# The first stage of a dynamic blur and convolution kernel: paired halves, and weight sums by a product with ones

## The chip, the cores and the metric

The kernel runs on the 8 cores of one Trainium2 chip; each core takes one of the 8 images and nothing is exchanged. The metric is the device time in microseconds of the slowest core, and the median over runs.

## The reference

Per image x (64 channels, 256 x 256), in fp32:

```
h   = relu(x . w1 + b1)                      # 64 -> 32 channels, per pixel
ks  = relu(h . w2 + b2) * 20 + 1             # one width per pixel
wgt = exp(-g / (2 (ks/3)^2)), g = u^2 + v^2 over 9 x 9; wgt /= sum(wgt)
e   = x + sum over the 81 taps of wgt[tap] * shifted x
e   = (e - mean) / sqrt(var + 1e-5)          # per channel, over the image
```

The second part takes e as its x: spatial filters (a 1x1 convolution to 9 values per pixel, normalised over the 9) times channel filters (from the pooled image by a two-layer network, normalised), both applied as a 3 x 3 product and sum, a leaky relu, a dense 3 x 3 convolution with 64 channels, its bias, and e added.

## The kernel before

The image is cut into an upper and a lower half of 128 rows; the 128 partitions hold the 64 channels of both. The first stage (blur) walks over 16 bands of 8 rows (`NBAND`), each in 4 column groups of 64 columns (`NQ`), so 64 column groups `m`; each has two units, `g = 8n + u`, one for each half (`s = u % 2`). The second stage (filters, products, convolution) goes by pairs of rows, 65 steps.

The stage 1 work of a unit: the width of each of its pixels is spread over 128 partitions by products with a selecting matrix (`spread_a`, L379: width parts in bf16, high, middle and low, so that the sum is exact); a vector operation multiplies the table of squared distances `g_neg` by it (`argument`, L802 on VectorE; three units of a band on GpSimd, L1124, which need ScalarE's copy L567); ScalarE takes the exponential (`weights`, L573); and `blur` (L415) multiplies windows of the image, transposed by the host and loaded as `xt`, by these 128 x 1024 weights. A window has 16 rows and 8 columns, so 128 partitions: 64 from band n and 64 from band n + 1. The weights lie there in two blocks (`k`) for each group of 8 columns. There are 9 products (`NJ`) in a unit, 7 of 128 columns and 2 of 64; each is fp32, which TensorE does as two instructions. The result of half s goes to PSUM partitions 64s to 64s + 63 of `low_ps`, so its product uses 64 columns of the array.

The weights' sum: in the pixel's own layout GpSimd multiplies the 81 taps by the width (L1116) for 20 of 32 values, ScalarE takes the exponential (L554), VectorE sums (L780); for the other 12 (`VA`) ScalarE exponentiates and accumulates (`weight_sums`, L547). VectorE takes the reciprocal, splits it in three bf16 parts (`split`, L756 to L765) as it does the width, TensorE turns it (`turn_parts`, L367), VectorE keeps it (L794), `spread_r` (L394) spreads it to both halves, ScalarE copies it out (`keep_r`, L560) and VectorE multiplies the blur by it (`normalised_blur`, L811). GpSimd adds the image (`enhance`, L1135), VectorE takes statistics (L817).

The width comes from the hidden layer two bands ahead: `hidden` (L358, fp32, weights of 128 columns), `hidden_max` (L731), `hidden_weigh` (GpSimd, L1106), `hidden_sum` (L739).

Every engine runs its own list in order; `band_steps` of each is the order written out by hand. SyncE loads the image rows of band n + 4 (`load_x`, L302, 1 MB) at the start of band n, and after each column group the window tiles of band n + 2 (`load_xt`, L307), which overwrite those of band n. The blur of band n waits for both band n's and band n + 1's tiles. PSUM has 8 banks: `abc_ps` 3, `low_ps` 2, `rs_ps` 1, hidden 1, turned parts 1.

Of the kernel before, what the change touches and what calls it, by code (L numbers as in the profile page):

```python
# [46 lines left out]
VA = 12  # L47
VP = 10
NP = (NV - VA) // VP
FIRST_HIDDEN = {0: 8, 1: 9, 2: 10, 3: 11, 4: 12, 6: 13}  # L50
SUM_SLOTS = 6
NBAND_BUF = 4
NABC = 3
POOL_UNITS = (1, 3, 7)
# [27 lines left out]
def _columns(*sizes):  # L82
    at, table = 0, {}
    for name, n in sizes:
# [5 lines left out]
L0_COLS, L0_N = _columns(("graw", 256), ("g81", TAPS0))  # L90
MLP_COLS, MLP_N = _columns(("w1", 2 * HID), ("w2", 2 * HID), ("b1", 2 * HID), ("b2", 1))
L1_COLS, L1_N = _columns(("ws", FR), ("bconv", 1), ("mb1", MID), ("mb2", TAPS), ("std", TAPS), ("mlp1", MID),
                         ("mlp2", TAPS * MID), ("pair", 256), ("wconv", CTAPS * 128))
BITS_COLS, BITS_N = _columns(("sel_a", NV), ("ident", 128))
# [12 lines left out]
def build(nc, x, xt, mlp, l0_const, l1_const, bits, sel_sf, bs, out):  # L107
    with ExitStack() as ctx:
# [14 lines left out]
        ones_row = sb("ones_row", [1, 128])  # L123
        stats = sb("stats", [128, NM, 6])
# [3 lines left out]
        g81_neg = l0c[:, L0_COLS["g81"]]  # L128
# [19 lines left out]
        eps_c, scratch_c = columns(89, 1), columns(90, 1)  # L148
# [5 lines left out]
        def carve(n):  # L154
# [6 lines left out]
        band_f = carve(NBAND_BUF * 1024)  # L161
        band = band_f.rearrange("p (n g k o) -> p n g k o", n=NBAND_BUF, g=NG, k=2)
        x_last = carve(XB)
        a_sb = carve(512)
        r_sb = carve(2 * 512).rearrange("p (n f) -> p n f", n=2)
        blurred = carve(2 * 512).rearrange("p (n f) -> p n f", n=2)
        hm = carve(2 * 256).rearrange("p (n f) -> p n f", n=2)
        taps = carve(2 * VP * TAPS0).rearrange("p (n v w) -> p n v w", n=2, v=VP)
        junk = carve(2 * TAPS0).rearrange("p (n w) -> p n w", n=2)
        a_st = carve(2 * 2 * 64)[0:AROWS, :].bitcast(BF16).rearrange("p (n k o) -> p n k o", n=2, k=2)  # L170
        a_parts = carve(96).bitcast(BF16).rearrange("p (k g v) -> p k g v", k=2, g=GROUPS)
        ksum, ka, kb, a_pix, s_pix, r_pix = (carve(NV) for _ in range(6))
        res_pix = [carve(NV) for _ in range(2)]
# [19 lines left out]
        h_ps, abc_ps, rs_ps, low_ps = banks[0], banks[2:5], banks[7], banks[5:7]  # L193
        first_h_ps = [banks[0], banks[7], banks[5], banks[6]]
        turned_a = [banks[1][:, 64 * k:64 * k + 64].bitcast(BF16)[0:AROWS] for k in range(2)]
# [10 lines left out]
            sem(n) for n in ("mlp_in", "l0c_in", "bits_in", "l1c_in", "halo_in"))  # L206
        nb1_done, g_done, setup_l1, borders, ones_done = (
            sem(n) for n in ("nb1_done", "g_done", "setup_l1", "borders", "ones_done"))
        a_kept, arg_pool = sem("a_kept"), sem("arg_pool")
        h_ready, hmax_done, hw_done, ksum_done = (sem(n) for n in ("h_ready", "hmax_done", "hw_done", "ksum_done"))  # L210
        k1_done, k2_done, ksq_done, a_ready = (sem(n) for n in ("k1_done", "k2_done", "ksq_done", "a_ready"))
        taparg_done, tapexp_done, s_ready, s_act, r_ready = (
            sem(n) for n in ("taparg_done", "tapexp_done", "s_ready", "s_act", "r_ready"))
        hi_done, res_done, mid_done, parts_done, parts_turned, stack_done = (
            [sem(f"{n}{k}") for k in range(2)]
            for n in ("hi_done", "res_done", "mid_done", "parts_done", "parts_turned", "stack_done"))
        abc_ready, arg_done, exp_done, bands_done = (
            sem(n) for n in ("abc_ready", "arg_done", "exp_done", "bands_done"))
        rs_ready, rs_done, blur_done, e_done, stats_done = (
            sem(n) for n in ("rs_ready", "rs_done", "blur_done", "e_done", "stats_done"))  # L220
# [34 lines left out]
        def hidden_bank(n, q):  # L255

            return h_ps if n > 1 else first_h_ps[q] if n == 0 else first_h_ps[q % 2]

        def on_pool(g):

            return g >= UB and g % UB in POOL_UNITS

        def pool_units(g):

            return sum(on_pool(i) for i in range(g))

        def argued(g):

            return (arg_pool, pool_units(g) + 1) if on_pool(g) else (arg_done, g + 1 - pool_units(g))

        def abc_read(g):

            return (a_kept, pool_units(g) + 1) if on_pool(g) else argued(g)

        def hidden_at(g):

            m = FIRST_HIDDEN.get(g) if g < UB else 2 * NQ + 2 + g // 2 if g % 2 == 0 else None
            return None if m is None or m >= NM else divmod(m, NQ)
# [21 lines left out]
        def _(sp):  # L300
# [45 lines left out]
        def _(pe):  # L346
            def hidden(n, q):

                m = NQ * n + q
# [4 lines left out]
                if n:  # L354
                    pe.wait_ge(hmax_done, m if n > 1 else m - 1)
                for t in range(NT):
                    c0 = 512 * q + 128 * t
                    mm = pe.matmul(hidden_bank(n, q)[:, 64 * t:64 * t + 64], band_input(n)[:, c0:c0 + 128], w1_sb,  # L358
                                   start=True, stop=True)
                mm.then_inc(h_ready, 1)  # L360

            def turn_parts(n, k):

                pe.wait_ge(parts_done[k], n + 1)
                if n + k:
                    pe.wait_ge(stack_done[1 - k], n + k)
# [120 lines left out]
            for q in range(NQ):  # L487
                hidden(0, q)
# [869 lines left out]
```

## Time and profile before

| | us |
|---|---|
| median of 3 runs | 1018.56 (1016.73 to 1020.35) |
| profiled execution, its own time | 1017.32 |
| span of the profiled execution, slowest core | 1015.5 (all cores 1006.2 to 1015.5) |
| TensorE busy | 967.5 (95%) |
| VectorE busy | 877.2 (86%) |
| GpSimd busy | 801.6 (79%) |
| ScalarE busy | 649.1 (64%) |

Busy times are of the whole span and hold both stages. A row of the timeline or of the groups names the line, the engine (PE is TensorE's products, PEld its weight loads, DVE VectorE, ACT ScalarE, POOL GpSimd, SPq SyncE's queue), the operation, the tiles out<-in, and a count. The profile is of one execution on its slowest core, core 2, and its times count from the start of the span.

### The profile page before, as it was taken

How to read it: one execution, taken by the hardware profiler on the slowest of the kernel's cores; microseconds unless marked ns; L12 is line 12 of the kernel's file. 1: busy time of each engine (PE TensorE's matmuls, PEld its weight loads, DVE VectorE, ACT ScalarE, POOL GpSimd, SP SyncE). 2: the span in 40 equal slices, each digit the busy share in tenths (PEclk: the TensorE clock that was granted, in tenths of full speed). 3: DMA queues.
4: the chain of work that ended last, by engine and by line, in shares of the span. 5: the costliest groups of instructions: out<-in, count | busy, mean ns of one | idle time of the engine just before them, and what ended most of it. 6: DMA issues, size and time to landing. Idle time of an engine off the chain costs nothing.

```text
span 1015.5 us, 18569 instructions; the slowest of 8 cores (1006.2 to 1015.5 us)
## 1 busy us (share of the span) xinstructions
PE 967.5 (95%) x6142; PEld 633.4 (62%) x6142; DVE 877.2 (86%) x1610; ACT 649.1 (64%) x1606; POOL 801.6 (79%) x740
## 2 busy tenths in 40 slices
PE   4999999999999999499999999999999999999996
PEld 4888888888888878345455555555555555554542
DVE  3699999999999987688999999999899999999993
ACT  1667777777776776246666667666666667655553
POOL 3367777777777776378988889988888889988895
PEclk9999999999999999559999999999999999999999
DMA  8423223222331111000111111111111111111112
GB/s 209 141 85 96 86 85 94 88 86 89 104 111 50 50 49 35 10 1 18 25 32 32 32 32 32 32 32 27 27 32 32 32 31 33 32 32 26 28 32 52
DMA packets 19498, 54.57 MB, mean 54 GB/s; under 512 B 3678, under 2 KB 4190, under 8 KB 17482
## 3 DMA queue, kind: packets, MB, share of 16 engines
q1 hardware_dynamic: 19114, 53.11, 19.2%
q8 instruction: 49, 0.80, 0.3%
q14 instruction: 47, 0.39, 0.1%
q10 hardware_dynamic: 288, 0.27, 0.1%
HBM read 36.33 MB, written 16.78 MB: 52 GB/s over the span
## 4 chain that ended last, share of the span: by engine, by line
POOL 31%; issue 30%; PE 17%; DVE 12%; ACT 8%; DMA 1%; POOLq 0%; SPq 0%; DVEq 0%
POOL work L1184 19%; PE bank L415 9%; POOL work L1190 7%; PE bank L358 4%; ACT work L547 3%; DVE work L765 3%; ACT work L573 2%; POOL work L1164 2%; POOL work L1158 2%; DVE work L746 2%; PE bank L379 2%; DMA image<-in_x 1%; ACT work L554 1%; DVE work L811 1%; POOL work L1173 1%
## 5 line engine op out<-in xcount | busy, mean ns | idle before, releaser
L480 PE MATMUL bank<-work,l1c 128*128 128x512 f32 x768 | 398.8, 602 | 0.7 <-ACT work L639 0.7
L927 DVE TENSOR_TENSOR work<-bank,image 128x512 f32<-128x512 f32 x520 | 349.1, 683 | 54.4 <-PE bank L465 53.1
L1184 POOL TENSOR_TENSOR work<-work 128x512 f32<-128x512 f32 x260 | 327.7, 1271 | 57.8 <-DVE work L927 57.8
L415 PE MATMUL bank<-work 128*64 128x128 f32 (+1 forms) x2304 | 269.4, 268 | 0.7 <-DVE work L811 0.7
L415 PEld LDWEIGHTS bank<-work 128*64 128x64 f32 x2304 | 230.6, 138 | 18.1 <-issue 1.5
L465 PE MATMUL bank<-work,sel_sf 108*128 108x512 bf16 x585 | 197.7, 393 | 2.2 <-DVE work L927 1.1
L480 PEld LDWEIGHTS bank<-work,l1c 128*128 128x128 f32 x768 | 142.2, 192 | 59.4 <-issue 27.1
L573 ACT ACTIVATE work<-work 128x1024 f32<-128x1024 f32 x128 | 134.3, 1049 | 52.2 <-DVE work L802 50.3
L465 PEld LDWEIGHTS bank<-work,sel_sf 108*128 108x128 bf16 x585 | 57.8, 99 | 149.4 <-DVE work L927 74.3
L1124 POOL TENSOR_TENSOR work<-l0c,work 128x1024 f32<-128x1024 f32 x45 | 106.2, 2361 | 30.8 <-PE bank L415 28.9
L650 ACT ACTIVATE work<-bank,l1c 64x256 f32<-64x256 f32 x256 | 119.1, 465 | 11.3 <-PE bank L480 9.0
L601 ACT ACTIVATE work<-work 128x8 f32<-128x8 f32 x65 | 13.5, 208 | 150.4 <-DVE work L900 150.4
L639 ACT ACTIVATE work<-work 64x256 f32<-64x256 f32 x258 | 106.5, 413 | 4.1 <-DVE work L944 1.8
L1135 POOL TENSOR_TENSOR image<-image,work 128x512 f32<-128x512 f32 x60 | 76.6, 1276 | 40.2 <-DVE work L811 40.2
L802 DVE TENSOR_TENSOR work<-l0c,bank 128x1024 f32<-128x1024 f32 x83 | 99.2, 1198 | 5.2 <-PE bank L415 4.5
L936 DVE TENSOR_TENSOR bank<-bank,work 128x512 f32<-128x512 f32 x130 | 89.5, 689 | 0.1
L1173 POOL TENSOR_TENSOR work<-work 128x512 f32<-128x512 f32 x65 | 82.6, 1271 | 5.1
L1106 POOL TENSOR_TENSOR work<-work,mlpc 128x256 f32<-128x256 f32 x64 | 46.7, 729 | 48.7 <-DVE work L731 48.7
L358 PE MATMUL bank<-mlpc,image 128*128 128x64 f32 x480 | 71.5, 299 | 13.4 <-DMA mlpc<-in_mlp 6.7
L1190 POOL TENSOR_TENSOR work<-work,image 128x512 f32<-128x512 f32 x64 | 75.5, 1180 | 7.3 <-ACT work L650 7.3
L358 PEld LDWEIGHTS bank<-mlpc,image 128*128 128x128 f32 x480 | 64.6, 210 | 17.2 <-DMA mlpc<-in_mlp 6.7
L445 PE MATMUL bank<-l1c,image 128*128 128x18 f32 x520 | 74.3, 277 | 0.0
(116 smaller groups left out, 1242.5 us busy)
## 6 DMA issues: line engine op xcount, KB each, us to landing
out<-work SPq DMA_DIRECT2D x128, 128.0 KB, 2.4
image<-in_x SPq DMA_DIRECT2D x14, 1024.0 KB, 6.5
work<-in_xt SPq DMA_DIRECT2D x51, 256.0 KB, 3.4
work<-in_xt SPq DMA_DIRECT2D x17, 288.0 KB, 3.9
image<-in_x SPq DMA_DIRECT2D x4, 256.0 KB, 6.9
work<-in_x SPq DMA_DIRECT2D x1, 1024.0 KB, 5.3
l1c<-in_l_const SPq DMA_DIRECT2D x1, 596.5 KB
image<-image SPq DMA_DIRECT2D x2, 128.0 KB, 2.5
```

Source lines behind the costliest of these rows:

```text
L358: mm = pe.matmul(hidden_bank(n, q)[:, 64 * t:64 * t + 64], band_input(n)[:, c0:c0 + 128], w1_sb, start=True, stop=True)
L415: mm = pe.matmul(low_ps[m % 2][C * s:C * s + C, out_lo:out_hi], xt_sb[:, NG * q + j, s, :], moving[:, lo:hi], start=(j == 0), stop=(j == N ...
L465: pe.matmul(spread_ps[t % 3][:, :], sel_sf_sb[:, t, :], sf_st[:, k % 2, :], start=True, stop=True).then_inc(spread_ready, 1)
L480: mm = pe.matmul(conv_ps[k % 2][:, :], wconv_sb[:, t, :], y1[:, (k - 1 + pair) % YSLOTS, :, dx:dx + W], start=(t == 0), stop=(t == CTAPS - 1))
L573: act.activation(t, t, ACT.Exp).then_inc(exp_done, 1)
L639: op = act.activation(y1[C * r:C * r + C, k % YSLOTS, s, 1:1 + W], summed[C * s:C * s + C, k % 2, W * r:W * r + W], ACT.Prelu, alpha=0.1)
L650: op = act.activation(stage[C * s:C * s + C, (k - 1) % 2, W * r:W * r + W], conv_ps[k % 2][C * r:C * r + C, W * s:W * s + W], ACT.Identity ...
L802: dve.tensor_tensor(band[:, g % NBAND_BUF], g_neg[:, g // UB % 2].unsqueeze(1).to_broadcast([128, NG, 2, 64]), a.unsqueeze(2).to_broadcast ...
L927: dve.tensor_tensor(dst.rearrange("p (r w) -> p r w", w=W), spread_ps[t % 3][:, :].rearrange("p (r w) -> p r w", w=W), E[:, r0:r0 + 2, dx: ...
L1124: pool.tensor_tensor(band[:, g % NBAND_BUF], g_neg[:, g // UB % 2].unsqueeze(1).to_broadcast([128, NG, 2, 64]), a_sb.rearrange("p (g o) -> ...
L1184: pool.tensor_tensor(acc, products[0], products[1], ALU.add).then_inc(suma_done, 1)
L1190: pool.tensor_tensor(rows_out, rows_out, E[:, 2 * k:2 * k + 2, 1:1 + W], ALU.add).then_inc(out_done, 1)
```

## The change

- The work goes by column group, both units together (`pair_step` in place of `band_steps`). In `blur` the products of the two halves alternate, block by block. `band` holds three pairs of weights in place of four units.
- The sum of the weights is a product: `weight_sums` multiplies a 128 x 64 matrix of ones by the unit's own weights, blocks k = 0 and 1 accumulated, 512 columns in fp32, into the half's partitions of `sum_ps`. ScalarE makes 1/sum of it as exp(-ln(sum)) (`sum_inverse`), one operation each on 128 x 512. The taps, their sums, the reciprocal's split, turn and spread, and `keep_r` are gone.
- VectorE forms every argument from PSUM; GpSimd's share and ScalarE's copy for it are gone.
- The width: ScalarE does relu and square (with the factor 20 and the 1 folded in), VectorE the reciprocal, ScalarE and GpSimd the split.
- The hidden layer runs 12 column groups ahead, its buffer lies in the place of the convolution's weights, which are loaded at the end of the stage. Bands 0 to 2 of the hidden layer are done before the first blur.
- SyncE issues the loads of image rows of all bands at the start, ahead of all window tiles from band 2 on.
- ScalarE loads its table sets by name, one ahead of the stage and one behind.

The four `pair_step` below are TensorE's, ScalarE's, VectorE's and GpSimd's, in this order; the removed functions stand in the kernel above.

```diff
-NBAND_BUF = 4
+PAIR_BUF = 3
 NABC = 3
-POOL_UNITS = (1, 3, 7)
+FIRST_PAIRS = 12
...
-            sp.dma_start(l1c[:, :], l1_const).then_inc(l1c_in, 16)
+            sp.dma_start(l1c[:, 0:WCONV_AT], l1_const[:, 0:WCONV_AT]).then_inc(l1c_in, 16)
             sp.dma_start(bs_row[:, :], bs).then_inc(l1c_in, 16)
             sp.dma_start(sel_sf_all[:, :].bitcast(U16), sel_sf).then_inc(l1c_in, 16)
+            for n in range(4, NBAND):
+                load_x(n)
             for n in range(NBAND - 1):
-                if n + 4 < NBAND:
-                    load_x(n + 4)
                 for q in range(NQ):
-                    sp.wait_ge(bands_done, UB * n + 2 * q + 2)
+                    sp.wait_ge(low_ready, NQ * n + q + 1)
                     load_xt(n + 2, q)
+            sp.wait_ge(ksum_done, NM)
+            sp.dma_start(l1c[:, WCONV_AT:], l1_const[:, WCONV_AT:]).then_inc(wconv_in, 16)
...
+            def blur(m):
+                n, q = divmod(m, NQ)
+                pe.wait_ge(exp_done, 2 * m + 2)
+                pe.wait_ge(*xt_loaded(n, q))
+                if m < 2:
+                    pe.wait_ge(hmax_done, 7 + m)
+                if m >= 2:
+                    pe.wait_ge(blur_done, m - 1)
+                for j in range(NJ):
+                    if j == NJ - 1 and q + 1 < NQ:
+                        pe.wait_ge(*xt_loaded(n, q + 1))
                     lo, hi = max(0, 128 * j - 64), min(128 * NG, 128 * j + 64)
                     out_lo, out_hi = max(0, 64 * (j - 1)), min(64 * NG, 64 * (j + 1))
+                    for s in range(2):
+                        moving = band[:, m % PAIR_BUF, s].rearrange("p g k o -> p (g k o)")
+                        mm = pe.matmul(low_ps[m % 2][C * s:C * s + C, out_lo:out_hi], xt_sb[:, NG * q + j, s, :],
+                                       moving[:, lo:hi], start=(j == 0), stop=(j == NJ - 1), skip_group_check=True)
+                mm.then_inc(low_ready, 1)
+            def weight_sums(m):
+                if m:
+                    pe.wait_ge(ln_done, m)
+                else:
+                    pe.wait_ge(hmax_done, 10)
+                for k in range(2):
+                    for s in range(2):
+                        mm = pe.matmul(sum_ps[C * s:C * s + C, :], ones_64[:, :], band[:, m % PAIR_BUF, s, :, k, :],
+                                       start=(k == 0), stop=(k == 1), skip_group_check=True)
+                mm.then_inc(sum_ready, 1)
+            def pair_step(m):
+                blur(m)
+                weight_sums(m)
+                if m % NQ == 0 and m // NQ + 1 < NBAND:
+                    turn_parts(m // NQ + 1)
+                if m + 3 < NM:
+                    for s in range(2):
+                        spread_a(2 * (m + 3) + s)
+                if m + FIRST_PAIRS < NM:
+                    hidden(m + FIRST_PAIRS)
...
+            turn_parts(0)
+            for g in range(3):
+                spread_a(g)
+            hidden(8)
+            hidden(9)
+            spread_a(3)
+            hidden(10)
+            spread_a(4)
+            spread_a(5)
+            hidden(11)
...
+            def sum_inverse(m):
+                act.wait_ge(sum_ready, m + 1)
                 if m >= 2:
                     act.wait_ge(blur_done, m - 1)
+                act.activation(r_sb[:, m % 2], sum_ps[:, :], ACT.Ln).then_inc(ln_done, 1)
+                act.wait_ge(ln_done, m + 1)
+                act.activation(r_sb[:, m % 2], r_sb[:, m % 2], ACT.Exp, scale=-1.0).then_inc(r_done, 1)
+            def pair_step(m):
+                after = m // NQ + 2
+                if m % NQ == 3 and after < NBAND:
+                    split_hi(after)
+                if m:
+                    sum_inverse(m - 1)
+                if m + 1 < NM:
+                    weights(2 * m + 3)
+                if m % NQ == 2 and after < NBAND:
+                    widths(after)
+                if m + 2 < NM:
+                    weights(2 * m + 4)
+                if m % NQ == 3 and after < NBAND:
+                    split_mid(after)
...
+            def pair_step(m):
+                if m % NQ == 1 and m // NQ + 1 < NBAND:
+                    keep_parts(m // NQ + 1)
+                if m + 2 < NM:
+                    argument(2 * m + 4)
+                if m:
+                    normalised_blur(m - 1)
+                if m + 2 < NM:
+                    argument(2 * m + 5)
+                if m + 11 < NM:
+                    hidden_max(m + 11)
+                if m + 10 < NM:
+                    hidden_sum(m + 10)
+                if m >= 2:
+                    statistics(m - 2)
+                if m % NQ == 2 and m // NQ + 2 < NBAND:
+                    inverse_width(m // NQ + 2)
...
+            def pair_step(m):
+                if m % NQ == 0 and m // NQ + 1 < NBAND:
+                    width_last(m // NQ + 1)
+                if m:
+                    enhance(m - 1)
+                if m + 11 < NM:
+                    hidden_weigh(m + 11)
+                if m % NQ == 3 and m // NQ + 2 < NBAND:
+                    width_residue(m // NQ + 2)
```

`hidden`, `hidden_max`, `hidden_weigh` and `hidden_sum` do the same work as before; the waits of `argument` are now for `sum_ready` of the pair three back, and those of `normalised_blur` for `r_done` and `low_ready`. `blur(m)` waits for both units' exponentials, the tiles and `blur_done`.

## Rows read from the trace of the kernel before

**Rows 1.** The page, busy us (share of the span) xinstructions.
```profile
PE 967.5 (95%) x6142; PEld 633.4 (62%) x6142; DVE 877.2 (86%) x1610; ACT 649.1 (64%) x1606; POOL 801.6 (79%) x740
```

**Rows 2.** Windows: us, busy us (x) of PE, PEld, DVE, ACT, POOL, clock, DMA share, GB/s.
```profile
31.10:405.60 374.50, 363.08 (x3792) 317.10 (x3791) 332.12 (x576) 271.07 (x661) 271.93 (x196) 1.00 0.26 79
405.60:460.00 54.40, 40.98 (x132) 23.02 (x130) 39.40 (x87) 18.17 (x46) 30.96 (x36) 0.53 0.02 5
```

**Rows 3.** Timeline of SyncE: start us, us, what.
```profile
110.79 0.59 SPq L302 DMA_DIRECT2D image<-in_x  x1
...
134.46 0.59 SPq L302 DMA_DIRECT2D image<-in_x  x1
```

**Rows 4.** Timeline of TensorE, 204.9 to 209 us.
```profile
204.92 1.04 PE L415 MATMUL bank<-work 128*64 128x128 f32 x8
205.90 0.40 PE L379 MATMUL bank<-work,bits 96*128 96x128 bf16 x4
206.22 0.98 PE L415 MATMUL bank<-work 128*64 128x128 f32 x8
...
207.95 1.10 PE L358 MATMUL bank<-mlpc,image 128*128 128x64 f32 x8 [0.16 <-DVE work L731]
```

**Rows 5.** Windows of the blur products alone (x counts those in flight too).
```profile
399.00:399.28 0.28, 0.28 (x5) 1.00 0.00 0
400.29:400.57 0.28, 0.28 (x9) 1.00 0.00 0
```

**Rows 6.** Timeline of TensorE where the halves meet.
```profile
398.48 0.24 PE L394 MATMUL bank<-work,bits 96*64 96x128 bf16 x1
398.58 0.27 PE L415 MATMUL bank<-work 128*64 128x128 f32 x1
```

**Rows 7.** Timeline of TensorE in the second stage.
```profile
602.29 1.02 PE L480 MATMUL bank<-work,l1c 128*128 128x512 f32 x2
603.15 0.38 PE L465 MATMUL bank<-work,sel_sf 108*128 108x512 bf16 x1
```

**Rows 8.** Groups by form, 50 to 370 us: busy, mean ns | idle before.
```profile
L573 ACT ACTIVATE work<-work 128x1024 f32<-128x1024 f32 x107 | 112.2, 1048 | 38.7 <-DVE work L802 38.7
...
L802 DVE TENSOR_TENSOR work<-l0c,bank 128x1024 f32<-128x1024 f32 x67 | 80.1, 1196 | 1.3 <-PE bank L415 1.3
...
L817 DVE BATCH_NORM_STATS2 stats<-image 128x6 f32<-128x512 f32 x54 | 36.7, 680 | 0.0
...
L731 DVE TENSOR_TENSOR work<-bank,mlpc 128x256 f32<-128x256 f32 x53 | 21.8, 411 | 0.2
```

**Rows 9.** Timeline at the end of the stage.
```profile
406.45 1.28 ACT L675 ACT_TABLE_LOAD   x1
...
407.23 1.26 POOL L1135 TENSOR_TENSOR image<-work 128x512 f32<-128x512 f32 x1 [1.87 <-DVE work L811]
```

**Rows 10.** Timeline of TensorE at the start.
```profile
25.24 0.31 PE L367 MATMUL bank<-bits,work 128*96 128x128 bf16 x1 [4.47 <-DVE work L765]
...
27.12 3.62 PE L358 MATMUL bank<-mlpc,image 128*128 128x64 f32 x16
...
31.10 2.18 PE L415 MATMUL bank<-work 128*64 128x64 f32 x10
```

**Rows 11.** DMA issues at 13.45 and at 16.04: KB, us to landing.
```profile
image<-in_x SPq DMA_DIRECT2D x1, 1024.0 KB, 14.9
...
image<-in_x SPq DMA_DIRECT2D x1, 1024.0 KB, 22.3
```

**Rows 12.** Timeline of SyncE at the start.
```profile
13.45 1.06 SPq L302 DMA_DIRECT2D image<-in_x  x2
...
16.04 0.36 SPq L302 DMA_DIRECT2D image<-in_x  x1
```

**Rows 13.** Windows at the start, columns as in rows 2.
```profile
20.00:25.00 5.00, 0.77 (x4) 0.58 (x3) 4.44 (x6) 0.88 (x1) 4.02 (x4) 1.00 1.07 253
25.00:30.00 5.00, 4.44 (x27) 4.29 (x27) 4.13 (x7) 2.23 (x3) 0.05 (x1) 1.00 0.98 371
```

More of the change, by code:

```diff
@@ L253, in band_input, with hidden_bank @@
             return E[:, r0:r0 + BAND, :].rearrange("p r w -> p (r w)")[:, 0:XB]
[L255 to L278, printed above, removed]
+        def hidden_bank(m):
+            return first_h_ps[m % 4] if m < 8 else banks[7] if m == 9 else banks[0]
         def tile_group(q):
@@ L399, in blur @@
[L399 to L412 removed]
+            def blur(m):
+                n, q = divmod(m, NQ)
+                pe.wait_ge(exp_done, 2 * m + 2)
[7 more added lines that the diff above has]
+                        pe.wait_ge(*xt_loaded(n, q + 1))
@@ new lines, in split_hi, with split_mid, weights @@
+            def split_hi(n):
+                act.wait_ge(a_ready, n + 1)
+                if n:
+                    act.wait_ge(parts_turned, n)
+                act.activation(a_parts[:, 0], a_pix, ACT.Copy).then_inc(hi_done, 1)
+            def split_mid(n):
+                act.wait_ge(res_done, n + 1)
+                act.activation(a_parts[:, 1], res_pix, ACT.Copy).then_inc(mid_done, 1)
+            def weights(g):
+                act.wait_ge(arg_done, g + 1)
+                t = band[:, g // 2 % PAIR_BUF, g % 2].rearrange("p g k o -> p (g k o)")
+                act.activation(t, t, ACT.Exp).then_inc(exp_done, 1)
@@ L569, in weights @@
-            def weights(g):
-                act.wait_ge(*argued(g))
-                t = band[:, g % NBAND_BUF].rearrange("p g k o -> p (g k o)")
-                act.activation(t, t, ACT.Exp).then_inc(exp_done, 1)
-            def band_steps(n):
-                for u in range(UB):
-                    g = UB * n + u
-                    if u == 7 and n + 2 < NBAND:
-                        square(n + 2)
-                    if g + 2 < UNITS:
-                        weights(g + 2)
-                    if u % 2 == 0 and g:
-                        keep_r(g // 2 - 1)
-                    if g + 4 < UNITS and on_pool(g + 4):
-                        keep_a(g + 4)
-                    if 3 <= u < 3 + NP and not is_last(n):
-                        tap_weights(n + 1, u - 3)
-                    if u < SUM_SLOTS and not is_last(n):
-                        weight_sums(n + 1, u * VA // SUM_SLOTS, (u + 1) * VA // SUM_SLOTS)
+                act.activation(r_sb[:, m % 2], sum_ps[:, :], ACT.Ln).then_inc(ln_done, 1)
@@ L657, in _ @@
             act.dma_start(l0c[:, :], l0_const).then_inc(l0c_in, 16)
-            act.wait_ge(eps_set, 1)
-            act.activation(scratch_c, eps_c, ACT.Square)
-            act.wait_ge(g_done, 2)
-            square(0)
-            tap_weights(0, 0)
+            act.preload_act_table_set("natural_log_exp_and_others")
+            act.wait_ge(eps_set, 2)
+            act.wait_ge(norm_steps, 2)
+            widths(0)
+            split_hi(0)
+            split_mid(0)
             weights(0)
-            for k in range(1, NP):
-                tap_weights(0, k)
             weights(1)
-            weight_sums(0, 0, VA)
-            square(1)
-            for n in range(NBAND):
-                band_steps(n)
-            keep_r(NM - 1)
+            widths(1)
+            weights(2)
+            split_hi(1)
+            split_mid(1)
+            for m in range(NM):
+                pair_step(m)
+            sum_inverse(NM - 1)
+            act.preload_act_table_set("sqrt_and_others")
             act.wait_ge(nvar_done, 1)
```

431 lines of the change are left out of this document (120 added, 311 removed).

## The prediction

> **What bounds the kernel now.** I read the page first. TensorE is busy 95% of the span, VectorE 86% [rows 1], but a mean over stages says nothing of one stage, so next came busy time by stretch. The stage that the change rewrites runs from the first blur product at 31.1 us to the last at about 405.6 us: 374.5 us at the full granted clock, TensorE busy for 363.1 of them, VectorE for 332, ScalarE and GpSimd for about 271 [rows 2]. Then 54 us follow at 0.53 of the clock, and the rest is the second stage, which the change leaves alone. The rhythm comes from SyncE's issues: a load of image rows is issued once a band of four column groups, at 110.79 and again at 134.46, so 5.92 us for one column group with both halves (a "pair" below) [rows 3]. The timeline of TensorE shows what fills it: eight fp32 products of 128 columns start within 0.98 us, that is seven steps of 0.11 us and a last one of about 0.2 us before the tile shape changes, then four spreads in 0.33 us [rows 4]. Nothing is idle between them. TensorE bounds this stage: what it saves per pair is saved 64 times.
>
> **Do two column halves run at once?** The whole change rests on this. Each half's product uses 64 of the array's columns. In the kernel before, two streams on different halves meet only for a moment, once a pair. Where fp32 products of one half follow each other, a stretch of 0.28 us touches 5 of them; where the tail of the upper half meets the head of the lower, the same stretch touches 9 [rows 5]. The bf16 products of the 1/sum spread, which alternate halves, start while three fp32 products that stand ahead of them in the program have not yet started: the first one at 398.48, the last fp32 of 128 columns at 398.58, and its two of 64 behind that [rows 6]. So a half doesn't wait for the other, and at least three products are looked past.
>
> **Removed and added on TensorE, per pair.** A fp32 product is two instructions. One of 128 columns takes 0.109 us (0.28 plus the 0.27 in flight, over 5, gives 0.11) and one of 64 half of it. A unit has 14 and 4: 14 x 0.109 + 4 x 0.055 = 1.75 us, so 3.50 for both halves now. Taken together: 1.75 + 0.05 for the start = 1.80.
> The new sums are four fp32 products of 512 columns, eight instructions. That form stands in the second stage: two of them start at 602.29 and the next product at 603.15, so 0.43 each [rows 7]. Four slots on each half, both halves at once: 1.72 us. From both sides: 1.72 if the halves overlap fully, 3.44 if not at all; I take 1.72 because the overlaps seen are fp32 and bf16 on just these halves [rows 5, 6].
> Spreading the width: four take 0.33 us and now eight come in a row, 0.55 us, with one change of tile shape (0.10) in place of two. The hidden layer keeps its 1.04 us to the next blur product (1.10 of its row, less 0.27 in flight, and 0.2 to the new shape) [rows 4], and 0.05 for the slow first step behind it. Turning the split widths, once a band, 0.1 per pair. The spread of 1/sum goes altogether.
> Sum: 1.80 + 1.72 + 0.10 + 0.55 + 1.04 + 0.05 + 0.10 = 5.36 us against 5.92. The gain is modest: pairing saves 1.70; what is left beside the blur shrinks from 5.92 - 3.50 = 2.42 to 1.84, so 0.58; the sums cost 1.72.
> Over the stage: 52 pairs with a hidden layer, 278.7; 9 without (5.36 - 1.04 + 0.10 = 4.42), 39.8; the last 3 with neither spread nor hidden, 3.62 each, 10.9. Together 329.4 us against 374.5: 45.1 gained.
>
> **Do the other engines fit in 5.36 us?** VectorE: two arguments at 1.20, statistics 0.68 and the blur as much (the same 512 elements), maximum 0.41 and the sum as much, and 0.15 for a band's copy and reciprocal: 4.73 us busy [rows 8], hidden with 0.6 to spare. It loses the tap sums and the splits and takes over the three arguments a band that GpSimd did. ScalarE: two exponentials of 1024 elements at 1.05 [rows 8], the logarithm and its exponential by half of that each: 3.2, and 0.2 for a band's small steps. GpSimd: the add, 1.26 [rows 9], the weighing, which is half as wide, and a few small ones: under 3. All are hidden by TensorE. The waits: the sums of pair m wait for the logarithm of m-1, which starts when sums m-1 end, while TensorE has spread, hidden and blur ahead of it (3.5 us against 0.5). The exponential that blur m+1 needs is queued on ScalarE behind both table functions of pair m-1: ready 2.4 us after sums m-1 end, wanted after 7. Stepping the split widths through three engines has about a band's time. These cost nothing unless TensorE falls under about 4.9.
>
> **The start of the loop.** Now the first blur is at 31.10 [rows 10]. After, the hidden layers of the third band come first. Their rows are the load issued at 13.45 that lands 14.9 later, at 28.4 [rows 11, 12]. 16 such instructions take 3.4 us at 27.12 (3.62 less what is in flight) [rows 10], 0.21 each, where 8 take 1.10 in all later [rows 4]: the half clock. Four groups are 32 of them, 6.8 us, and 12 spread instructions at twice their 0.055, 1.3: 36.5, or 5.4 later. The clock was at half through this stretch and the first pair will still see some of it: +3 (0 to 5).
>
> **The loads of image rows.** Before, the fourth of them is issued at 16.04 and lands 22.3 us later, at 38.4 [rows 11, 12]; the rest go out one per band. After, eleven more loads of 1 MB stand on SyncE's queue at once, and the window tiles of the third band, which the blur of the second needs too, are issued behind them. Loads of one queue land in the order of issue here [rows 11, 12]. 11.5 MB more, less 0.4 MB of the convolution's weights: at 371 GB/s (25 to 30 us) 31 us, at 253 (20 to 25) 46 [rows 13]. I take 371, as the loads of whole image rows land in that stretch: 37 + 31 + 2 = 70 to 71. (37 is 38.4 less 1.3 for the 0.4 MB; 2 the tiles' own.) TensorE wants the tiles for pair 4, at 36.5 + 3 + 4 x 5.4 = 61. So it stands for 10 us (0 to 24), one time only; all later tiles have a band's time. Idle, it drops to the half clock. Behind the 4.5 us of idle that end at 25.24 it ran at half until past 33 (ten blur instructions take 2.18 us at 31.10) [rows 10], which is some 4 us lost; behind the idle between the stages the clock averages 0.53 over 54 us with 41 us of TensorE work [rows 2], some 19 lost. I take 5 (0 to 19). The idle time covers no other work, as all wait for TensorE.
>
> **The end of the stage.** The last add ends at 408.5, 2.9 us behind TensorE [rows 9]; in the chain ahead of it a copy becomes logarithm and exponential, +0.6. The square root's table load (1.28 us) [rows 9] was covered by the statistics and stays so: nothing.
>
> Total: -45.1 + 5.4 + 3 + 10 + 5 + 0.6 = -21.1 us. The profiled execution took 1017.32 for a span of 1015.5; that gives 996.2, and as the median of the runs is 1.24 above the profiled one, 997.5 us.
>
> **Rivals.**
> (a) The halves overlap, but starts keep the program's order. Then products go a1, a2 with b1, b2 with a3: the sums take five slots of 0.43, not four, and the blur one more: +0.48 per pair, 31 us, of which the later want of the tiles gives back 2: 1026, slower. It decides from +0.33 us a pair on. Against it: the order of the starts [rows 6]. For it: the looked-past products there are short. The Trainium skill, "TensorE: Matmul & The Clock Gate", Part 3, "The mechanism", has just this rule, that matmuls start and end strictly in program order and only weight loads are pulled ahead; by it the time would be (a)'s 1026, by the rows 997.5, and here the trace doesn't agree.
> (b) No overlap of fp32 streams in bulk: 1.70 + 1.72 more, 64 times 3.42 = 219 us, less the 15 of the stall: about 1201. The nine products in one stretch [rows 5] speak against it, though that is a fraction of a microsecond.
> (c) The tiles aren't late (transfers faster, or served between the loads): 15 us less, 982.5. Against it: only some 500 GB/s would close the gap, and the stretches at the start show none [rows 13].
> (d) Another engine or a wait sets the pair at 5.7 or so, or the half clock stays as it does between the stages: 1011 to 1020.
> (e) The logarithm and the exponential swap tables: two loads of 1.28 a pair, ScalarE at 3.4 + 2.6 = 6.0: 64 x 0.64 = 41, about 1037. Against it: one preload names a set with both.
>
> **Chances.** Forecast 0.56; (a) 0.12; (b) 0.05; (c) 0.12; (d) 0.12; (e) 0.03. Range 978 to 1022: it leaves out (b), (e), most of (a). Within 0.3% (3 us) is about what a measurement can't tell from no change. Faster: the forecast, (c) and most of (d), 0.76; same 0.06; slower, (a), (b), (e) and a little of (d), 0.18. The forecast's own range is 987 to 1010.
>
> **What would show it.** Blur instructions in a paired stretch at about 0.055 us a piece; sums of a pair in about 1.75 us from first to last start; a band period of 21.5 us; one gap of TensorE of about 10 us at the fifth pair, ended by the window tiles' transfer, with half clock behind it; the blur's first start near 36; ScalarE with one or two table loads; halo transfers issued near 388. The prediction is wrong if the paired streams step at 0.109, if the gap is over 25 us or none, or if VectorE has no idle time left.

## The result, and the profile after

The changed kernel takes 981.94 us in the median, the kernel before 1018.03 on the same chip: a ratio of 0.964, 95% interval 0.9616 to 0.9664. It is faster, by 36 us, where 21 were forecast. In one of its four runs the cores of one die had a lower granted clock and the time was 1092.73 us; here and below such slow runs are left out of the ratios. The profiled execution took 982.36 us for a span of 980.3.

First the page of the changed kernel: span and busy time by engine.

```profile
span 980.3 us, 17885 instructions; the slowest of 8 cores (970.2 to 980.3 us)
PE 928.6 (95%) x6126; PEld 548.2 (56%) x6126; DVE 808.5 (82%) x1430; ACT 589.0 (60%) x1256; POOL 656.4 (67%) x697
```

TensorE is busy for 95% of the span as before [rows 1], and in the new stage without a break but for one hole (windows below), so it bounds that stage too. Its timeline on core 2 (start us, us, line, what, xcount) shows the new rhythm. The first block is the start of the stage, the second the middle, the third its end, where the hidden layers and then the spreads have run out. A group is a column group with both its halves, the pair of the prediction.

```profile
37.42 3.68 PE L367 MATMUL bank<-work 128*64 128x64 f32 x36
...
44.39 1.98 PE L367 MATMUL bank<-work 128*64 128x64 f32 x36
46.20 1.89 PE L379 MATMUL bank<-work,ones 128*64 128x512 f32 x8
48.02 0.62 PE L346 MATMUL bank<-work,bits 96*128 96x128 bf16 x8
48.48 1.06 PE L326 MATMUL bank<-mlpc,image 128*128 128x64 f32 x8
49.46 1.98 PE L367 MATMUL bank<-work 128*64 128x64 f32 x36
...
58.63 1.06 PE L326 MATMUL bank<-mlpc,image 128*128 128x64 f32 x8
```
```profile
199.25 1.98 PE L367 MATMUL bank<-work 128*64 128x64 f32 x36
204.41 1.98 PE L367 MATMUL bank<-work 128*64 128x64 f32 x36
```
```profile
346.81 1.98 PE L367 MATMUL bank<-work 128*64 128x64 f32 x36
351.00 1.98 PE L367 MATMUL bank<-work 128*64 128x64 f32 x36
...
362.89 1.93 PE L367 MATMUL bank<-work 128*64 128x64 f32 x36
364.65 1.89 PE L379 MATMUL bank<-work,ones 128*64 128x512 f32 x8
366.37 1.93 PE L367 MATMUL bank<-work 128*64 128x64 f32 x36
```

From start to start, the group at 44.39 spends 1.81 us on the blur of both halves (36 instructions), 1.82 on the sums, 0.46 on eight spreads and 0.98 on the hidden layer: 5.07. The group at 199.25, with a turn of the split widths in it, takes 5.16. One with neither hidden layer nor turn takes 4.19 (346.81 to 351.00), one of the last three 3.48 (362.89 to 366.37).

Windows of the same core (us, busy us (x) of PE, PEld, DVE, ACT, POOL, clock, DMA share, GB/s) cut the time where its character changes.

```profile
37.40:59.50 22.10, 22.10 (x242) 16.28 (x241) 15.77 (x24) 12.81 (x21) 7.20 (x9) 1.00 1.00 336
59.50:75.30 15.80, 0.19 (x3) 0.08 (x3) 3.39 (x7) 1.94 (x3) 2.00 (x2) 0.57 0.86 257
75.30:80.00 4.70, 4.70 (x42) 3.91 (x44) 0.00 (x0) 0.00 (x0) 0.00 (x0) 0.63 0.02 7
80.00:369.70 289.70, 289.70 (x3454) 204.11 (x3450) 243.97 (x363) 194.20 (x285) 116.33 (x133) 1.00 0.21 55
369.70:424.00 54.30, 40.21 (x126) 22.63 (x125) 38.53 (x85) 18.63 (x46) 30.52 (x36) 0.53 0.02 5
```

Against [rows 2] the stage runs from 37.4 to 369.7 us instead of 31.1 to 405.6, with one hole in it, from 59.5 to 75.3, in which TensorE only ends what it had begun (0.19 us). VectorE has 46 us free in the 290 behind 80. The stretch between the stages is as it was, 54 us at 0.53 of the clock.

Groups of instructions on the page (x, busy us, mean ns, idle before and what ended it), the first of the kernel before, the others of the changed kernel. Below them rows of DMA issues (KB each, median us to landing): the image rows in the kernel before, in the changed kernel, and the window tile that the changed kernel issues at 41.14:

```profile
L415 PE MATMUL bank<-work 128*64 128x128 f32 (+1 forms) x2304 | 269.4, 268 | 0.7 <-DVE work L811 0.7
```
```profile
L367 PE MATMUL bank<-work 128*64 128x128 f32 (+1 forms) x2304 | 130.0, 268 | 15.6 <-issue 15.6
...
L527 ACT ACTIVATE work<-bank 128x512 f32<-128x512 f32 x64 | 38.2, 597 | 86.3 <-PE bank L379 85.9
```
```profile
image<-in_x SPq DMA_DIRECT2D x14, 1024.0 KB, 6.5
```
```profile
image<-in_x SPq DMA_DIRECT2D x14, 1024.0 KB, 29.5
...
work<-in_xt SPq DMA_DIRECT2D x1, 256.0 KB, 34.1
```

The blur's 2304 instructions (same count) hold TensorE for 130.0 us, where they held it for 269.4 before; the mean of one is 268 ns in both, its whole flight, so durations don't show the pairing and busy time does. ScalarE waits for TensorE's sums, 86 us in all; TensorE waits for nothing but the one hole. The profile names no releaser for the hole ("issue"), but the tile issued at 41.14 lands 34.1 us later, at 75.2, and TensorE goes on at 75.3. The fourteen row loads into the image's tile need 29.5 us in the median from issue to landing, where those of the kernel before need 6.5.

**The ledger.** Before the first blur +6.3 (37.42 against 31.10). The loop 332.3 in place of 374.5, -42.2. All behind it 610.6 in place of 609.9, +0.7. Sum -35.2, the difference of the spans. The loop itself: 52 groups at 5.09 (5.07 and a quarter of the turn's 0.09), 9 at 4.19 and 3 at 3.5 are 312.9; the hole 15.8; the first group takes 6.97 to 44.39, 1.9 too long, as its blur still steps at half pace (3.68 us in its row where all later have 1.98), though the clock column reads 1.00 there; what is left, 1.7, is the half clock behind the hole (4.7 us at 0.63 of the clock lose just that).

### The profile page after: what moved, and what is told of

It reads as the page before. It is cut to its first block, busy times and chain, and to the rows that moved or that the text cites. A ratio compares the mean times of both kernels' runs of the same rounds, so it can differ in the third digit from the quotient of the medians.

```text
span 980.3 us, 17885 instructions; the slowest of 8 cores (970.2 to 980.3 us)
## 1 busy us (share of the span) xinstructions
PE 928.6 (95%) x6126; PEld 548.2 (56%) x6126; DVE 808.5 (82%) x1430; ACT 589.0 (60%) x1256; POOL 656.4 (67%) x697
## 4 chain that ended last, share of the span: by engine, by line
PE 35%; POOL 32%; issue 26%; DVE 3%; DMA 2%; SPq 1%; ACT 1%; POOLq 0%; DVEq 0%
POOL work L1051 20%; PE bank L367 13%; PE bank L379 11%; POOL work L1057 7%; PE bank L326 5%; PE bank L346 3%; POOL work L1031 2%; POOL work L1025 2%; DMA image<-in_x 2%; POOL work L1040 1%; DVE work L814 1%; PE bank L440 1%; SPq L274 1%; PE bank L404 1%; DVE bank L823 0%
## 5 line engine op out<-in xcount | busy, mean ns | idle before, releaser
L723 DVE TENSOR_TENSOR work<-l0c,bank 128x1024 f32<-128x1024 f32 x128 | 155.5, 1216 | 35.2 <-PE bank L346 35.2
L367 PE MATMUL bank<-work 128*64 128x128 f32 (+1 forms) x2304 | 130.0, 268 | 15.6 <-issue 15.6
L520 ACT ACTIVATE work<-work 128x1024 f32<-128x1024 f32 x128 | 129.0, 1043 | 8.7 <-DVE work L723 8.6
L367 PEld LDWEIGHTS bank<-work 128*64 128x64 f32 x2304 | 121.5, 140 | 21.3 <-issue 16.9
L379 PE MATMUL bank<-work,ones 128*64 128x512 f32 x512 | 121.1, 593 | 0.0
L527 ACT ACTIVATE work<-bank 128x512 f32<-128x512 f32 x64 | 38.2, 597 | 86.3 <-PE bank L379 85.9
L326 PEld LDWEIGHTS bank<-mlpc,image 128*128 128x128 f32 x480 | 67.6, 220 | 13.3 <-DMA mlpc<-in_mlp 7.5
## 6 DMA issues: line engine op xcount, KB each, us to landing
image<-in_x SPq DMA_DIRECT2D x14, 1024.0 KB, 29.5
```

The lines of the kernel that those rows point to most:

```text
L326: mm = pe.matmul(hidden_bank(m)[:, 64 * t:64 * t + 64], band_input(n)[:, c0:c0 + 128], w1_sb, start=True, stop=True)
L367: mm = pe.matmul(low_ps[m % 2][C * s:C * s + C, out_lo:out_hi], xt_sb[:, NG * q + j, s, :], moving[:, lo:hi], start=(j == 0), stop=(j == N ...
L379: mm = pe.matmul(sum_ps[C * s:C * s + C, :], ones_64[:, :], band[:, m % PAIR_BUF, s, :, k, :], start=(k == 0), stop=(k == 1), skip_group_c ...
L520: act.activation(t, t, ACT.Exp).then_inc(exp_done, 1)
L723: dve.tensor_tensor(band[:, m % PAIR_BUF, s], g_neg[:, m // NQ % 2].unsqueeze(1).to_broadcast([128, NG, 2, 64]), a.unsqueeze(2).to_broadca ...
```

## The experiments

Experiments 1 to 4 were timed on one chip and 5 to 8 on another, each beside the kernel before (1017.94 and 1017.34 us). Line numbers in a block are those of the kernel that it shows.

**1. The row loads once a band, as before.** Is the hole made by the eleven queued loads, and by nothing else? The rival is that a buffer, or the first groups' width chain, is late.

```diff
-            for n in range(4, NBAND):
-                load_x(n)
             for n in range(NBAND - 1):
+                if n + 4 < NBAND:
+                    load_x(n + 4)
                 for q in range(NQ):
```

> The changed kernel with the loads of image rows issued one per band again, as before the change. Theory (queue order): TensorE's 15.9 us of standing at the fifth column group comes from the window tiles that lie behind eleven loads. It goes, and the half clock behind it (some 2 us): 982 - 17 = 965 us (962 to 968), the column groups stay at 5.07 us. Rival (the standing is the machine's start, any transfer of the third band is late by then): 978 to 982.

Measured: 964.07 us, ratio 0.947 (0.9456 to 0.9484). Windows of its slowest core, its first blur and its last sums:

```profile
30.00:60.00 30.00, 30.00 (x311) 23.86 (x312) 20.84 (x32) 15.96 (x25) 10.68 (x15) 1.00 0.30 91
60.00:85.00 25.00, 25.00 (x296) 17.75 (x294) 21.60 (x39) 16.16 (x25) 10.00 (x13) 1.00 0.36 111
```
```profile
35.87 3.68 PE L367 MATMUL bank<-work 128*64 128x64 f32 x36
...
349.40 1.89 PE L379 MATMUL bank<-work,ones 128*64 128x512 f32 x8
```

TensorE is busy through 30 to 85 us at full clock: the hole and the half clock behind it are gone, and the DMA share falls from 1.00 to 0.30 in this stretch. From the first blur to the last sums it is 313.5 us, where the changed kernel has 330.7 (37.42 to 368.13): 17.2 less, where the two terms are 15.8 + 1.7 = 17.5. The medians differ by 17.9. The first blur comes 1.55 earlier as well, but that can't be put down to the edit: over the eight cores it starts between 33.4 and 36.0 us here and between 33.4 and 38.4 in the changed kernel. The place of eleven transfers in one queue cost the changed kernel a third of the 54 us that it could have gained.

**2. The kernel before, with the row loads at the start.** The same edit alone, on the other kernel.

```diff
+            for n in range(4, NBAND):
+                load_x(n)
             for n in range(NBAND - 1):
-                if n + 4 < NBAND:
-                    load_x(n + 4)
```

> The kernel before with nothing changed but that all loads of image rows are issued at the start. Theory (queue order): the window tiles of the third band land at 75 us there too; the blur of its second band asks for them about 62 us, so TensorE stands some 13 us and then runs some us at the half clock: 1018 + 15 = 1033 (1028 to 1040). Rival: no such wait, 1018.

Measured: 1029.4 us, ratio 1.0109 (1.0094 to 1.0124), so 1.1% slower. Its timeline:

```profile
73.89 2.15 PE L415 MATMUL bank<-work 128*64 128x64 f32 x10 [14.89 <-issue]
...
76.52 1.76 PE L415 MATMUL bank<-work 128*64 128x128 f32 x8
```

The same hole, ending 1.4 us sooner and of nearly the same size (14.89 us, 15.61 in the changed kernel), in a kernel whose blur isn't paired, and eight blur instructions behind it take 1.76 us where they take 0.98 in all later [rows 4]: half clock. The last long run of blur products starts 14 us later than in the kernel before (416.66 against 402.28), but the span is only 10 longer. The other 4 went behind the stage. The first window is of this kernel, the second of core 6 in the profiled execution of the changed kernel, whose slowest core has 0.53 there:

```profile
418.00:470.00 52.00, 37.03 (x156) 21.74 (x155) 39.16 (x88) 17.88 (x45) 31.00 (x36) 0.64 0.03 6
```
```profile
370.00:424.00 54.00, 40.62 (x150) 23.49 (x151) 43.72 (x96) 22.79 (x58) 34.37 (x39) 0.65 0.03 6
```

The clock is at half for less of this stretch than on the slowest core of the kernel before (0.64 against 0.53 [rows 2]). That isn't the edit's alone: the cores of one execution differ in it. Behind the last product of the loop the kernel before takes 604.7 us on four of its cores and 609.7 to 610.0 on the other four, the changed kernel 605.5 to 605.9 on three and 610.3 to 610.7 on five; in this experiment it is 604.7 to 605.8 on all eight.

**3. The blur one half after the other.** The pairing of the blur undone, all else as changed: what is the overlap worth?

```diff
-                for j in range(NJ):
-                    if j == NJ - 1 and q + 1 < NQ:
+                for s, j in [(s, j) for s in range(2) for j in range(NJ)]:
+                    if j == NJ - 1 and s == 0 and q + 1 < NQ:
...
-                    for s in range(2):
+                    if True:
```

> The changed kernel with the blur products of the upper half all ahead of those of the lower. Theory (pairing pays, and the halves are looked past by some three products only): 1.75 us more per column group less 0.3 where the halves meet, 64 times 1.45 = 93, less about 6 of the standing at the fifth: 982 + 87 = 1069 (1055 to 1085). Rival (TensorE finds the other half however far it stands behind): 982 to 990.

Measured: 1069.68 us, ratio 1.0506 (1.0488 to 1.0524). Windows of the blur's products alone (us, busy us of PE and PEld with x, clock), in the changed kernel, then in this one, and this one's timeline:

```profile
205.00:205.28 0.28, 0.28 (x10) 0.28 (x8) 1.00 0.00 0
```
```profile
202.50:202.78 0.28, 0.28 (x5) 0.28 (x4) 1.00 0.00 0
```
```profile
201.71 3.23 PE L367 MATMUL bank<-work 128*64 128x64 f32 x33
204.68 0.64 PE L379 MATMUL bank<-work,ones 128*64 128x512 f32 x1
204.78 0.39 PE L367 MATMUL bank<-work 128*64 128x128 f32 x3
205.01 1.88 PE L379 MATMUL bank<-work,ones 128*64 128x512 f32 x7
...
208.26 3.23 PE L367 MATMUL bank<-work 128*64 128x64 f32 x33
```

A stretch of 0.28 us touches 10 instructions when the halves alternate and 5 when they don't; before, the denser stretch was only where two streams met [rows 5], now it is the bulk. The group takes 6.55 us (201.71 to 208.26) for 5.07, and the kernel 88 us more. Without the pairing of the blur the change would be a loss of 5%. The timeline shows one thing more: the first product of the sums, which belongs to the upper half, starts at 204.68, ahead of three blur instructions of the lower half that stand before it in the program. (A product is two instructions; what follows counts instructions.)

**4. The sums one half after the other.** Sharper on the order of the starts: a1 to a4 are the four instructions of the upper half's sums, b1 to b4 those of the lower. If starts keep the program's order, a1 a2 a3 a4 b1 b2 b3 b4 leaves no overlap but one slot; if a few may be passed, most of it stays.

```diff
-                for k in range(2):
-                    for s in range(2):
+                for s in range(2):
+                    for k in range(2):
```

> The changed kernel with the two sum products of the upper half ahead of the two of the lower, four instructions each. Theory (at least three products are looked past): three of the four slots are still shared, 5 slots of 0.43 us in place of 4: 64 times 0.43 = 27.5, less 2 of the standing: 1007 (1000 to 1010). Rival (starts keep the order of the program, rival (a) of the prediction): 7 slots, 64 times 1.29 = 82 less 5: 1059. If the look is deeper than three: 982.

Measured: 984.47 us, ratio 0.9668 (0.9648 to 0.9687). Its timeline, from the first product of the sums to the next operation:

```profile
200.48 1.94 PE L379 MATMUL bank<-work,ones 128*64 128x512 f32 x8
202.35 0.26 PE L335 MATMUL bank<-bits,work 128*96 128x128 bf16 x1
```

The sums take 1.87 us instead of 1.82, and the kernel 2.5 us more (64 x 0.05 = 3). I expected 1007 and was wrong: I had taken it that three instructions are passed and counted one slot too many. The single records give the count: two instructions start 7 ns apart (200.479 and 200.486 us) and the next at 200.911, so b1 starts beside a1 while a2, a3 and a4, ahead of it in the program, have not started. Three passed is just enough for four and four. The rival, program order, would have given 1059 and falls.

**5. The blur by threes.** Three products (six instructions) of one half, then three of the other: for full overlap more than three instructions would have to be passed.

```diff
-                for j in range(NJ):
-                    if j == NJ - 1 and q + 1 < NQ:
+                for j, s in [(j, s) for j0 in range(0, NJ, 3) for s in range(2) for j in range(j0, j0 + 3)]:
+                    if j == NJ - 1 and s == 0 and q + 1 < NQ:
...
-                    for s in range(2):
+                    if True:
```

> The changed kernel with the blur products alternating between the halves by three blocks (six instructions) and not by one. Theory (three products are looked past): at each of the five changes of half three instructions are shared and three are not: 36 instructions in about 22 to 25 slots in place of 18, so 0.4 to 0.75 us a column group, 25 to 48 us in all: 1005 to 1030. Rival (a) of the prediction (starts in the order of the program): one shared at each change, 31 slots, 1.4 us, 982 + 85 = 1067. If the look is six deep or more: 982.

Measured: 991.91 us, ratio 0.9752 (0.9736 to 0.9767). Its timeline:

```profile
204.38 2.03 PE L367 MATMUL bank<-work 128*64 128x64 f32 x33
206.19 0.59 PE L379 MATMUL bank<-work,ones 128*64 128x512 f32 x1
206.25 0.39 PE L367 MATMUL bank<-work 128*64 128x128 f32 x3
...
208.28 0.26 PE L335 MATMUL bank<-bits,work 128*96 128x128 bf16 x1
```

Blur and sums take 3.90 us (from 204.38 to the next operation at 208.28) in place of 3.63 (44.39 to 48.02): 0.27 a group. At the end of the loop it is 14 us late (last sums at 382.42 and 368.13). Of these, 10 reach the end: here too the stretch behind the loop is the shorter one on all eight cores (605.4 to 606.5 us), with more of it at full clock:

```profile
382.00:436.00 54.00, 38.32 (x151) 21.67 (x148) 41.41 (x91) 19.81 (x51) 32.42 (x37) 0.65 0.02 5
```

That is less than I expected (1005 to 1030), a miss, and far from the rival's 1067. In the single records (a1 204.385, a2 204.492, a3 204.550, b1 204.556 us) b1 starts together with a3 and not with a1 or a2, while a4, a5 and a6 have not started: again three passed, and not a fourth, though the program holds b1 back for nothing else. The loss is small because from there on the halves run side by side: the next 29 starts take 1.59 us, 0.055 each, as when they alternate.

**6. Half of the sums.** Does TensorE's time set the loop all the way down? This kernel sums block k = 0 of the weights only; the other block's part of each sum is left out and a constant added in its place.

```diff
-                for k in range(2):
+                for k in range(1):
...
-                                       start=(k == 0), stop=(k == 1), skip_group_check=True)
+                                       start=True, stop=True, skip_group_check=True)
...
-                act.activation(r_sb[:, m % 2], sum_ps[:, :], ACT.Ln).then_inc(ln_done, 1)
+                act.activation(r_sb[:, m % 2], sum_ps[:, :], ACT.Ln, bias=ks_one_c).then_inc(ln_done, 1)
```

> The changed kernel with only the first of the two blocks summed, and a constant added ahead of the logarithm to keep it finite: the second half of each weight sum is left out. It takes 0.86 us a column group from TensorE. Theory (TensorE bounds the stage): 5.07 to 4.21 us a group; VectorE's own steps there add to about 4.25 us of issue and then bound it: 64 times 0.7 to 0.86, less the standing that grows by 3.4: 933 (928 to 942). Rival (VectorE or a wait is already as long as TensorE): 965 to 982.

Measured: 943.67 us, ratio 0.9267 (0.9251 to 0.9284), 38 us under the changed kernel, and outside the 928 to 942 that I expected. A band runs from one turn to the next, and a window of the middle (columns as above):

```profile
201.95 0.26 PE L335 MATMUL bank<-bits,work 128*96 128x128 bf16 x1
...
202.93 1.08 PE L326 MATMUL bank<-mlpc,image 128*128 128x64 f32 x8 [0.27 <-DVE l1c L688]
...
219.86 0.26 PE L335 MATMUL bank<-bits,work 128*96 128x128 bf16 x1
```
```profile
85.00:330.00 245.00, 236.86 (x3113) 181.75 (x3109) 231.95 (x353) 190.32 (x277) 112.70 (x131) 1.00 0.23 63
```

A group now takes 17.91 / 4 = 4.48 us, where TensorE alone would need 5.09 - 0.87 = 4.22 (two of the four 0.43 us slots on each half gone): TensorE waits for VectorE's maxima, and VectorE is busy for 232 of 245 us. I had expected VectorE to bound the group at 4.25 us; it settles 0.23 above that. So the cover that the prediction gave the other engines reaches down to about 4.5 us a group, where it had named 4.9. Above that, TensorE's time counts in full: the sums' 0.05 in experiment 4 and the blur's 0.27 and 1.48 in experiments 5 and 3 all lengthen the loop.

**7. The best order of the loads.** Experiment 1, with the third band's rows ahead of the window tiles, since the hidden layer of the third band stands in front of the first blur.

```diff
+            load_x(2)
             for q in range(NQ):
                 load_xt(0, q)
                 load_xt(1, q)
-            load_x(2)
```

> Loads of image rows one per band, and the third band's rows issued ahead of the window tiles of the first two. Theory: the standing goes as in the kernel with the loads by band (-17), and the hidden layers of the third band, which the first blur waits behind, start 2.7 us sooner, when the spreads ahead of them end: 962 (959 to 966). Rival (tiles late for the first blur, or the start bound elsewhere): 965 and no better than with the loads by band alone.

Measured: 960.44 us, ratio 0.9442 (0.9427 to 0.9457), the fastest of all that compute the reference. The first blur starts at

```profile
32.68 3.68 PE L367 MATMUL bank<-work 128*64 128x64 f32 x36
```

3.2 us earlier than in experiment 1, and the span of the slowest core is 3.2 shorter (958.6 and 961.8 us). Here the start of the first blur tells something: over the eight cores it lies between 30.4 and 32.7 us, below all eight of experiment 1.

**8. GpSimd takes every fourth argument.** The part of the change by which VectorE forms every argument, undone in effect (ScalarE copies the spread width to SBUF, GpSimd multiplies, from unit 7 on). In short:

```diff
+        def on_pool(g):
+            return g >= 7 and g % 4 == 3
...
-                act.wait_ge(arg_done, g + 1)
+                act.wait_ge(*argued(g))
```

> The changed kernel with every fourth unit's argument formed by GpSimd from a copy by ScalarE, as before the change. Theory (TensorE bounds the stage, VectorE has about 0.8 us to spare in 5.07): no difference, 982 within 3; VectorE's work in the stage falls by 32 times 1.2 us, GpSimd's rises by 32 times 2.36. Rival (that VectorE forms every argument is what made the gain or what now bounds): over 5 us either way.

Measured: 981.45 us, ratio 0.965 (0.9633 to 0.9668): no difference from the changed kernel's 981.94. In the middle of the stage,

```profile
85.00:330.00 245.00, 245.00 (x2915) 175.26 (x2916) 182.60 (x296) 173.45 (x267) 156.93 (x144) 1.00 0.20 55
```

VectorE has 62 us free where it had 37 (208.47 of 245 busy in the same stretch of the changed kernel), GpSimd pays for it, TensorE is busy without a break in both, and the time stands still. Here, moving the arguments to VectorE is free, and worth nothing by itself.

## Why the prediction was right, and where it was off

The direction, the mechanism (overlapping halves, TensorE bounding the loop, one hole for the tiles) and the time's place in the range of 978 to 1022 were right. But 981.94 lies outside the forecast's own 987 to 1010, and on the time of rival (c), whose mechanism didn't happen. The sum came out 14 us short of the gain (-21.1 against -35.2), made of misses of both signs:

| term | forecast | measured |
|---|---|---|
| loop's groups, 64 | 329.4 | 312.9 |
| first blur later | +5.4 | +6.3 |
| first group at half pace | +3 | +1.9 |
| TensorE stands for the tiles | +10 | +15.8 |
| half clock behind it | +5 | +1.7 |
| end of stage and all behind | +0.6 | +0.7 |

**The pairing.** The fp32 streams of the two halves run at once, 0.055 us an instruction of 128 columns and 1.81 us a group (forecast 1.80), and the four sums take 1.82 with the shape change (1.72 + 0.10). The terms on which everything rested stood, and with them the claim that TensorE bounds the loop (experiments 3 and 6).

**The group's other pieces were sized too high, and this is the largest miss: 5.36 forecast, 5.09 measured.** Two pieces were counted twice. The change of tile shape was in the spreads' 0.55 already and was added once more: 0.46 for the eight, 0.09 less. The slow first step behind the hidden layer lies in the 1.81 of the blur and was charged again, 0.05, and the hidden layer itself takes 0.98, not 1.04. The turn of the split widths comes once in four groups, 0.09 each, 0.02 a group, where 0.10 was charged. Together 0.28, less 0.01 by which the blur is longer. Small pieces of 0.1 us and less, 64 times, were 17 us.

**The standing.** Right in kind and place (the fifth group, wanted at 59.6, forecast 61), but the gap was 15.8 us and not 10: the eleven loads took from 37.5 to 73.8, 36.3 us, where the sum had 31. It took the rate of the best 5 us (371 GB/s [rows 13]); 11.5 MB in 36.3 us are 317. A mean over the loaded stretch, between the two rows of [rows 13], was the number to take.

**The half clock.** Forecast 5, measured 1.7. It was priced from two places where it lasts long. The start was misread: in the kernel before TensorE steps at half pace from its first product on, so the 4.5 us of idle ahead of 25.24 didn't bring it about, and the clock column reads 1.00 there all the same [rows 13]:

```profile
6.65 7.16 PE L358 MATMUL bank<-mlpc,image 128*128 128x64 f32 x32 [6.65 <-DMA mlpc<-in_mlp]
```

Between the stages the clock reads 0.53 over 54 us. Behind the hole it was full again at 78.7, 3.4 us after work resumed, though the hole was 15.8 us long. Nearly unbroken work alone doesn't end it: between the stages of the changed kernel TensorE is busy for 19.8 of the 20 us from 400 on, and the clock stays at half. What tells the two apart, the runs don't settle.

```profile
400.00:420.00 20.00, 19.82 (x59) 10.08 (x59) 17.55 (x35) 8.09 (x22) 16.70 (x18) 0.50 0.00 1
```

**The other engines.** Covered, as forecast, with VectorE at 84% of the loop and ScalarE waiting for TensorE. VectorE's work was summed too high, 4.73 us a group against 4.33 (208.47 us in 245 at 5.09 a group). The arguments' move is free (experiment 8).

**The rivals.** (a), starts in program order: refuted three times, by 1059 against 984 in experiment 4, 1067 against 992 in experiment 5, and the single starts in the changed kernel, where instructions of the two halves start 6 and 7 ns apart (44.388 and 44.394 us, 44.494 and 44.501) though two of one half stand in a row in the program. The rule of the Trainium skill, "TensorE: Matmul & The Clock Gate", Part 3, "The mechanism", that starts keep program order, doesn't hold between column halves here. (b), no overlap: out by the result; experiment 3, which leaves the blur only the overlap where the halves meet, prices that part at 88 us. (c), tiles in time: didn't happen, though the measured time is the 982.5 forecast for it; experiment 1 made it happen and gave 964, 18 us less. (d) and (e): not seen; nothing but TensorE sets the group, and ScalarE loads one table set ahead of the stage (at 1.69 us) and one behind (at 371.34).

## What to carry to other kernels

Where TensorE bounds a loop and its products are 64 columns wide, let the two column halves alternate: in this kernel it was worth 88 us of 1070. Two or four instructions of one half in a row made next to no difference (0.05 us a group), six cost 0.27, eighteen 1.48. When an edit moves transfers to the front of a queue, add up the bytes that now stand ahead of the transfer wanted soonest: this one move cost 18 us of a 54 us gain. When a group's time is multiplied by 64, list the pieces from start to start in one timeline, so that no shape change or pipeline step is in two of them.

## What the runs showed of the hardware

- An instruction starts ahead of three earlier ones on the other column half: in the kernel before and in experiments 3, 4 and 5, each in the single records. Experiments 3 and 5, where more stand ahead, show that it isn't four. Four and four instructions of 512 columns lose only 0.05 us by standing in half order.
- An fp32 product of 512 columns takes 0.43 us for each of its two instructions on 64 columns of the array too, with both halves at it at once (eight in 1.82 us with the shape change behind them).
- One core's share of the row loads, all cores loading, was about 317 GB/s over 36 us, and 336 in the best 22 us.
- A standing of 15.8 us cost only 1.7 us of clock, where I had priced 5. The stretch between the stages runs at 0.53 of the clock on some cores and at 0.65 on others of one and the same execution (cores 2 and 6 of the changed kernel), and what lies behind the loop then takes 610 or 605 us. As the metric is the slowest core, this hides or adds some 4 us, as in experiments 2 and 5, where all eight cores have the shorter one. What decides it stays open.
